# A two-layer recurrent and attention block on one core: the tail of its memory stage merged in an order given as a table

## What was changed

The rule that merged the four sequences is replaced by a string of 115 letters, one for each piece: c takes the next piece of the chain, g of the gates, b of the biases, p of the peaks. The order within each sequence stays. The sync engine's program after the row loads is now driven by the same list: the stores of the last group are placed at its last output piece (the values ahead of the parts), a Toeplitz slice is loaded behind the bias product that frees its slot, and each group's bias is stored behind that group's last product. No arithmetic changes.

```diff
+TAIL = ("gpccpcggpcgpgpgggcpcgbpgggpbgpbgpcgpgpgbpgbgpcgcpbgggpcgpbbc"
+        "gcgpggpbgbccgpgcbggcpcgbpcgcpbbgpgpgpbgpbpgbbbgpgpgpgbp")
+
+
 def tail_order():
 
     chain = []
     for k in range(5):
-        chain += [[(f"out{8+k}", NG - 2)] if k < 3 else [], [("chain", NG - 1, 1, k)]]
-    chain = [a + b for a, b in zip(chain[::2], chain[1::2])] + [[(f"out{k}", NG - 1)] for k in range(11)]
+        chain += [(f"out{8+k}", NG - 2)] if k < 3 else []
+        chain.append(("chain", NG - 1, 1, k))
+    chain += [(f"out{k}", NG - 1) for k in range(11)]
     gates = [("gates", g, n) for g in range(NG) for n in range(len(GATES))]
     biases = [piece for g in range(NG) for piece in [("flip", g)] + [("bias", g, i) for i in range(GT)]]
     peaks = [("peak", n) for n in range(PEAKS)]
-    order = []
-
-    def take(pieces, count):
-
-        for _ in range(min(count, len(pieces))):
-            order.append(pieces.pop(0))
-
-    for n, pieces in enumerate(chain):
-        order += pieces
-        take(gates, 1)
-        take(biases, n * 5 // 8 - (n - 1) * 5 // 8)
-        take(gates, min(1 if n else 2, max(len(gates) - len(GATES), 0)))
-        take(peaks, 1 if n else 0)
-    while gates or biases or peaks:
-        take(gates, 1)
-        take(biases, 1)
-        take(peaks, 2)
-
-    return [("tail",)] + order
+    pieces = dict(c=iter(chain), g=iter(gates), b=iter(biases), p=iter(peaks))
+    return [("tail",)] + [next(pieces[kind]) for kind in TAIL]
...
         for twin in (False, True):
             load_rows(sp, keep, 1, 1, twin, keep["qk_loaded"][1])
-        for n in range(SLOTS, SLOTS + GT):
-            load_toeplitz(n)
-        store_parts(3)
-        store_values(3)
-        for n in range(SLOTS + GT, NT):
-            load_toeplitz(n)
-        for g in range(NG):
-            store_biased(g)
+        for piece, *at in ORDER[ORDER.index(("tail",)):]:
+            if (piece, *at) == ("out10", NG - 1):
+                store_values(NG - 1)
+                store_parts(NG - 1)
+            elif piece == "bias":
+                g, i = at
+                if g * GT + i + SLOTS < NT:
+                    load_toeplitz(g * GT + i + SLOTS)
+                if i == GT - 1:
+                    store_biased(g)
```

## The program it belongs to

```python
x = L0_attn_x
xn = _layernorm(x, axis=-1)
s = _L0_attn_ref(xn, ...)          # recurrence: fast and slow state, neuromodulation
...
# attention of the second layer
att = jnp.einsum('nqd,nkd->nqk', qm, km)
att = jax.nn.softmax(att, axis=-1)
...
att_out = jnp.einsum('nqk,nkd->nqd', att + batch_pos, vm)
...
# ternary feed-forward of the second layer
rms = jnp.sqrt(jnp.sum(x * x, axis=-1, keepdims=True)) / jnp.sqrt(jnp.asarray(d, x.dtype))
x_norm = x / (rms + EPS)
return jnp.einsum('bsd,fd->bsf', x_norm, w_q)
...
h = jax.nn.gelu(_ternary_linear(x, w_up), approximate=False)
return _ternary_linear(h, w_down)
```

## The kernel as it stood

| quantity | before |
|---|---|
| time, median of 3 runs | 1259.35 us (1257.52 to 1266.01) |
| the profiled execution's own time | 1267.45 us |
| its span | 1265.7 us |
| TensorE matmul busy | 1116.0 us, 88% of the span |
| VectorE busy | 964.4 us, 76% |
| ScalarE busy | 711.9 us, 56% |
| TensorE busy from 318 to 493 us | 121.7 of 175 us |
| VectorE busy from 318 to 493 us | 99.8 of 175 us |

### Profiler output for the unedited kernel

How to read it: one execution, slowest core, us unless ns; L and a number is a source line. 1 busy time by engine, 2 the same in 40 slices (tenths; PEclk the granted TensorE clock), 3 DMA queues, 4 the chain that set the end, 5 groups by cost and what they waited for, 6 DMA issues and landing times. The chain is left out here.

```text
span 1265.7 us, 26288 instructions
## 1 busy us (share of the span) xinstructions
PE 1116.0 (88%) x7841; PEld 571.7 (45%) x7841; DVE 964.4 (76%) x1859; ACT 711.9 (56%) x1338; POOL 146.1 (12%) x254
## 2 busy tenths in 40 slices
PE   4899898999775767999998999999999989999843
PEld 2788787888454543233332333332333323333232
DVE  3623654646546665899997999998999979999855
ACT  1434342452212310788886888867888868888600
POOL 2221141410101101000000000000000000000052
PEclk8898998999767786899998999998999989999966
DMA  4030103022161262432243045322422421353201
GB/s 128 2 108 1 35 1 55 23 39 24 31 84 50 41 78 35 38 32 24 28 39 39 11 33 40 28 25 31 35 26 22 39 42 13 29 39 32 47 2 33
DMA packets 189167, 46.28 MB, mean 37 GB/s; under 512 B 172374, under 2 KB 185846, under 8 KB 189028
## 3 DMA queue, kind: packets, MB, share of 16 engines
q1 hardware_dynamic: 189028, 44.53, 27.9%
HBM read 37.45 MB, written 7.05 MB: 35 GB/s over the span
## 5 line engine op out<-in xcount | busy, mean ns | idle before, releaser
L1728 DVE TENSOR_REDUCE mxp<-ps 128x1 f32<-128x512 f32 x1048 | 654.9, 682 | 31.0 <-PE ps L1589 30.4
L1710 ACT ACTIVATE prob<-ps 128x512 f32<-128x512 f32 x1024 | 532.2, 603 | 118.1 <-PE ps L1610 118.0
L1652 PE MATMUL ps<-prob,vh 128*32 128x512 f32 x2048 | 275.6, 610 | 0.0
L1589 PE MATMUL ps<-kb,qb 64*128 64x512 bf16 x524 | 204.7, 391 | 7.9 <-issue 7.5
L1589 PE MATMUL ps<-ks,qs 64*128 64x512 bf16 x524 | 204.8, 391 | 0.4 <-DVE mxp L1728 0.4
L1604 PE MATMUL ps<-qs,ks 64*128 64x512 bf16 x514 | 198.8, 387 | 7.1 <-ACT prob L1710 7.1
L1609 PE MATMUL ps<-qs,ks 33*128 33x512 bf16 x514 | 196.8, 383 | 0.0
L1610 PE MATMUL ps<-qb,kb 33*128 33x512 bf16 x514 | 196.8, 383 | 0.0
L1603 PE MATMUL ps<-qb,kb 64*128 64x512 bf16 x514 | 195.6, 381 | 0.0
L1589 PEld LDWEIGHTS ps<-kb,qb 64*128 64x128 bf16 x524 | 48.8, 93 | 257.0 <-DVE mxp L1728 211.9
L1194 ACT COPY lv<-ps 128x512 f32<-128x512 f32 (+1 forms) x96 | 52.6, 550 | 77.3 <-PE ps L601 77.3
(11 more groups left out here) (277 smaller groups left out, 1354.6 us busy)
## 6 DMA issues: line engine op xcount, KB each, us to landing
qb<-qk_parts SPq DMA_DIRECT2D x162, 32.0 KB
kb<-qk_parts SPq DMA_DIRECT2D x162, 32.0 KB
qs<-qk_parts SPq DMA_DIRECT2D x162, 32.0 KB
ks<-qk_parts SPq DMA_DIRECT2D x162, 32.0 KB
toeplitz<-rel_table SPq DMA_DIRECT2D x16, 320.0 KB, 5.2
qk_parts<-qkparts SPq DMA_DIRECT2D x16, 192.0 KB, 3.0
w1e<-in_ffn_w SPq DMA_DIRECT2D x8, 176.0 KB, 2.7
w3e<-in_ffn_w SPq DMA_DIRECT2D x8, 176.0 KB, 2.7
```

What stands on the lines that cost most here:

```text
L1589: return mm(ps[:, bank, :], queries[buf][rows, f * P:(f + 1) * P], keys[buf][rows, k0:k0 + 512], start=True, stop=True)
L1652: ins = mm(ps[32 * n:32 * n + VW, OB, :], vh[:, j, kt, :], prob[:, v % RING, n, :], start=(v % HV == 0), stop=(v % HV == HV - 1))
L1710: nc.scalar.activation(prob[:, u // QUAD % RING, u % QUAD, :], ps[:, EB + (j * NU + u) % ER, :], ACT.Exp).then_inc(*act_s.ends(f"e{j}.{u}"))
L1728: return v.tensor_reduce(mxp[:, h % 2, f, k:k + 1], ps[:, bank, :], AX.X, ALU.max)
```

## Measured

Run time went down by 3.6%.

The change made the kernel 46 us faster. The median of four runs is 1215.38 us (1213.1 to 1216.67) against 1260.68 us (1257.52 to 1266.01); the ratio is 0.9635 with a 95% interval of 0.9596 to 0.9673. The forecast was 1239 us with a range of 1222 to 1255 us: the direction was right, the gain more than twice the one forecast.

The account below looks back on a forecast made before the run. Bound taken: the tail's order, TensorE and VectorE waiting for each other. 31 steps at 4.6 us (143 us), 3 us ahead and 9 to 11 us behind make 156 us instead of 175, about 20 us less: 1239 us, range 1222 to 1255.

Parts of the forecast that it names:

- The tail: Stretch from 318 to 493 us, up to attention; claimed bound by piece order, shrinking from 175 to 156 us.
- a loss: In the tail, a bias product may wait some microseconds for its Toeplitz slice, because row loads wait for the chain's end.
- The step that failed: In the tail, time from one peak to the next put at 4.6 us, so 31 steps take 143 us.
- the old rates of 6.95 and 2.9 us: In the old tail, the first 15 peaks came 6.95 us apart; the last 17 steps took 2.9 us each.
- the two ends: Tail time outside the peak steps: 3 us ahead of the first peak, 9 to 11 us behind the last.
- The rival that didn't come: Chain keeps tail steps at 6.95 us until the last output piece: 18 us later, 1277 us; slower by over 1%: 0.08.

## Review

### Why the forecast had the direction right and the size wrong

**The main cause.** The tail was not bound by work but by an order in which TensorE and VectorE stood still for each other, and the new merge of all four sequences removes most of that: VectorE's busy time in the tail is the same (101.7 and 98.8 us), its idle time falls from 76.6 to 28.4 us, and the tail from 178.3 to 127.2 us. On TensorE 28.3 us of these 51.1 us were idle time, and 22.8 us came off its busy time as its granted clock rose from 0.73 to 0.91; the new order brought both, and how much of the gain hangs on the clock stays open. The gain belongs to the merge as a whole. With only the 32 peaks spread as in the new table the kernel gained 16.8 us; with only chain, gates and biases merged anew 11.1 us, or 14.5 us once a wait for a Toeplitz slice was taken away; with both, 46 us, 15 us more than the two halves together. Each half leaves the other's waits: with the peaks alone TensorE still waited 10.1 us for the squares of the gates and 7.4 us for the scaled inputs of their transposes; with the others alone it still waited 15.8 us for the peaks' reductions. That a piece of a third sequence is needed to cover both kinds of wait, and that this is why the halves add up to less than the whole, is argued from these rows; the runs show the sums.

**What was right.** The forecast said that order and not busy time bounds the tail, that no work is removed, and that nothing behind the tail changes; attention and output took 772.6 us before and 773.9 us after. It started the peaks at the head of the tail: the first one came 3.1 us behind the last triangular solve instead of 20.7 us. It named a loss, a bias product waiting for its Toeplitz slice; TensorE waited 5.7 us for one.

**The step that failed.** The forecast put the time from one peak to the next at 4.6 us, an estimate between 3.8 us, TensorE's busy time per peak, and the old rates of 6.95 and 2.9 us. Measured were 3.85 us; over 31 steps that is 23 us, most of what the forecast of about 20 us missed. Two things were mis-sized. The 3.8 us were taken for a floor, worked out from 121.7 us of matmuls at a clock of 0.71 to 0.75; the same 532 matmuls took 100.1 us once most of their waits were gone and the clock stood at 0.91, 3.1 us per peak, so there was room below 3.8 us, and that the new step came out next to it is chance. And the allowance for waits above it, 0.8 us per step, was a guess from the old order, which says little about what a new one leaves. The rest are the two ends. The forecast's tail of 156 us begins at 318 us, 3.2 us behind the last solve; counted from the same point the new tail took 124.0 us. It kept 3 us ahead of the first peak, which now starts at once. And it carried 9 to 11 us over behind the last peak, where 4.6 us were left: attention follows the last group's last bias product by 5.4 us both before and after, and that product had moved ahead of the last peak.

**The rival that didn't come.** To come out slower, the steps ahead of the last output piece would have had to stay at 6.95 us, with 22 peaks ending at 471 us. The steps up to the 22nd peak took (403.2 - 314.8) / 21 = 4.2 us and the last ten 3.1 us each. The chain alone did not set that rate.

**What looked like causes.** The new sync program alone gained nothing (ratio 1.0004, 0.9977 to 1.0031), but without it the new order would have given 13.6 us of its gain back (32.4 us were gained so), by waits for slices: TensorE stood 18.7 us for them instead of 5.7 us, up to 12.0 us for one, and the stores of the bias, issued only at the end, would have been the next limit. The forecast treated the sync program as a loss only and did not see that it was a condition. The granted clock was tried alone in the old order: useless matmuls in TensorE's waits raised it from 0.73 to 0.84 over the last 127 us of the tail, and the time moved by 1.8 us (4.5 less to 1.0 more). That doesn't rule the clock out. The real matmuls there got only 5.7 us shorter, against 22.8 us in the change, nearly all of it in the last 35 us, and that part became 4.4 us shorter; just ahead of it the useless matmuls outlasted the waits and cost 2.5 us. What the clock is worth, in the old order or the new, stays open.

### What to carry to other kernels

Where several dependent sequences share in-order engines, compare the busiest engine's time with the length of the stage, and change the merge as a whole: here the peaks alone, or the other three sequences alone, left the waits of the rest and showed about a third of what was to be had. Don't take TensorE's busy time out of a stretch with many waits for a floor: here the same 532 matmuls shrank from 122.9 to 100.1 us when the waits went and the granted clock rose from 0.73 to 0.91. Matmuls added to fill waits must not outlast them. And let the DMA program follow the new order, since a fixed one that cost nothing before can become the next limit.

### What the runs showed of the hardware

TensorE's clock followed its waits. In the tail it was granted 0.73 of full before and 0.91 after, a mix of its two levels, 1.2 and 2.4 GHz; the four down products of 32 matmuls each took 6.36, 5.37, 5.38 and 4.75 us before and 4.42, 4.21, 3.73 and 3.73 us after. The Trainium skill, page "TensorE: Matmul & The Clock Gate", Part 1, says that the array's clock is halved when the engine has been idle and full when it has been busy; the trace agrees, and so do the added matmuls, with 0.84 instead of 0.73. What this was worth alone is not told by that run: its real matmuls took 5.7 us less and its time moved by 1.8 us, with the added matmuls in the way.

Four stores of the bias held the sync queue 7.16 us in the kernel after, where four Toeplitz loads issued just ahead of them took 1.77 us; the last four stores in the same kernel took 3.76 us. Why these stores are slower to issue, and why not always by as much, was not tried.
